# Delta rule: the norm's scaling on ScalarE, its epsilon on GpSimd, its root at the end of the unit

### Which function is being tuned?

```python
S = S * alpha_t[..., None, None]
kv = jnp.einsum('bhk,bhkv->bhv', k_t, S)
S = S + jnp.einsum('bhk,bhv->bhkv', k_t, (v_t - kv) * beta_t[..., None])
o_t = jnp.einsum('bhk,bhkv->bhv', q_t, S)
...
var = jnp.mean(jnp.square(o), axis=-1, keepdims=True)
o = o * lax.rsqrt(var + EPS) * norm_w
o = o * (z * jax.nn.sigmoid(z))
out = jnp.einsum('btv,hv->bth', o.reshape(b_, t_, VAL_DIM), out_w)
```

### What does the change do?

ScalarE's squares take the scale 128^-0.5, so their sums are means. GpSimd adds epsilon in place of VectorE. The root of unit u stands at the end of unit u behind the decay products (`gammas`, `fades`), where it had stood near the start of unit u+1. ScalarE scales the result in four activations at the start of unit u+1 in place of VectorE's one multiplication.

```diff
@@ gdn_act
     def squares(u):
         act.wait_ge(s["O"], u + 1)
         for j in range(G):
-            ins = act.activation(k.On[:, j * DK:(j + 1) * DK], ps[0:T, 6, j * DK:(j + 1) * DK], ACT.Square,
+            ins = act.activation(k.On[:, j * DK:(j + 1) * DK], ps[0:T, 6, j * DK:(j + 1) * DK], ACT.Square, scale=DK ** -0.5,
                                  accum_out=k.var_eps[:, j:j + 1])
         ins.then_inc(s["squares"], 1)
+
+    def scale_out(u):
+        act.wait_ge(s["o_rstd"], u + 1)
+        for j in range(G):
+            ins = act.activation(k.On[:, j * DK:(j + 1) * DK], ps[0:T, 6, j * DK:(j + 1) * DK], ACT.Copy, scale=k.rstd[:, j:j + 1])
+        ins.then_inc(s["On"], 1)
...
     for u in range(UNITS - AHEAD):
         a = u + AHEAD
+        if u:
+            scale_out(u - 1)
         keys(a, 0)
         solve(u, "A")
...
     for u in range(UNITS - AHEAD, UNITS):
         more = is_unit(u + 1)
+        scale_out(u - 1)
         solve(u, "A")
...
-    for part in (1, 0, 2, 3, 4):
+    cross_head_act(act, k, s, 0, 1)
+    scale_out(UNITS - 1)
+    for part in (0, 2, 3, 4):
         cross_head_act(act, k, s, 0, part)
@@ gdn_dve
     def tail(u, slot):
         g = u % NG
-        if slot == 1:
-            dve.wait_ge(s["squares"], u + 1)
-            dve.tensor_scalar(k.var_eps[:, :], k.var_eps[:, :], 1.0 / DK, 1e-6, ALU.mult, ALU.add).then_inc(s["o_var"], 1)
-        elif slot == 2:
-            dve.wait_ge(s["o_rstd"], u + 1)
-            dve.tensor_tensor(four(k.On), four(ps[0:T, 6, 0:G * DK]), k.rstd[:, :].unsqueeze(2).to_broadcast([T, G, DK]),
-                              ALU.mult).then_inc(s["On"], 1)
-        elif slot == 3:
+        if slot == 3:
...
     for u in range(UNITS - AHEAD):
-        if u:
-            tail(u - 1, 1)
-            tail(u - 1, 2)
...
     for u in range(UNITS - AHEAD, UNITS):
-        tail(u - 1, 1)
-        tail(u - 1, 2)
...
-    for slot in range(6):
+    for slot in (3, 5):
@@ gdn_pool
     def root(u):
+        pool.wait_ge(s["squares"], u + 1)
+        pool.tensor_scalar(k.var_eps[:, :], k.var_eps[:, :], 1e-6, None, ALU.add).then_inc(s["o_var"], 1)
         pool.wait_ge(s["o_var"], u + 1)
         pool.tensor_tensor(k.rstd[:, :], k.var_eps[:, :], k.minus_half[:, :], ALU.pow).then_inc(s["o_rstd"], 1)
...
         if u:
             sums(u + AHEAD)
-            root(u - 1)
         if h2 is not None:
             join(pool, k, s, h2, 0)
         gammas(u + AHEAD)
@@
         if is_unit(u + AHEAD + 1):
             fades(u + AHEAD + 1)
+        root(u)
     for u in range(UNITS - AHEAD, UNITS):
         h3, h2 = head_due(u, 3), head_due(u, 2)
-        root(u - 1)
+        if u > UNITS - AHEAD:
+            root(u - 1)
```

### Where does the old version spend its time?

One profiled execution on the slowest core, in us unless ns is written; L12 is line 12 of the kernel. 1 busy time (PEld: TensorE's weight loads), 2 busy tenths in 40 slices (PEclk: granted clock), 3 DMA queues, 4 the chain that ended last, 5 costly groups with the idle time before them and its releaser, 6 DMA issues.

```text
span 1914.9 us, 39982 instructions
## 1 busy us (share of the span) xinstructions
PE 1837.5 (96%) x15048; PEld 1331.2 (70%) x15048; DVE 1221.8 (64%) x3371; ACT 681.2 (36%) x1755; POOL 696.3 (36%) x726
## 2 busy tenths in 40 slices
PE   7799999999899999999999999999999999999999
PEld 4466766776676666666445766666659979889698
DVE  6878888878766776777766766767655334234332
ACT  4223333333334555555000355565642211121211
POOL 4634443444215676666000166666634000000000
PEclk9889999999999999999999999999999999999999
DMA  5111101110103010010000000100030000000000
GB/s 186 29 22 21 31 15 28 23 25 14 23 15 124 25 37 25 26 37 20 1 1 1 10 20 20 29 20 20 20 144 34 1 10 1 10 1 1 10 1 10
DMA packets 94591, 52.22 MB, mean 27 GB/s; under 512 B 77256, under 2 KB 86336, under 8 KB 93632
## 3 DMA queue, kind: packets, MB, share of 16 engines
q1 hardware_dynamic: 94400, 49.65, 9.8%
HBM read 44.18 MB, written 5.45 MB: 26 GB/s over the span
## 4 chain that ended last, share of the span: by engine, by line
PE 68%; issue 2%; DVE 2%; ACT 1%; POOL 1%; DVEq 0%; ACTq 0%; POOLq 0%
PE ps L2534 18%; PE ps L1517 6%; PE ps L2406 5%; PE ps L2065 5%; PE ps L1539 5%; PE ps L1555 4%; PE ps L1594 4%; PE ps L1573 4%; PE ps L2612 3%; PE ps L1660 2%; PE ps L1526 2%; PE ps L1605 1%; PE ps L1581 1%; PE ps L1642 1%; PE ps L556 1%
## 5 line engine op out<-in xcount | busy, mean ns | idle before, releaser
L1978 POOL TENSOR_TENSOR h_w<-h_w 125x336 int32<-125x336 int32 x384 | 335.9, 904 | 210.8 <-ACT h_w L1759 210.7
L1863 DVE CUSTOM_DVE_ANT_0 h_w<-ps,h_w 112x375 f32<-112x375 f32 x512 | 263.4, 544 | 0.8 <-issue 0.5
L903 DVE SCALAR_TENSOR_TENSOR big_b<-ps,taps,big_b 128x444 f32<-128x444 f32 (+2 forms) x288 | 193.9, 673 | 34.3 <-ACT big_b L790 15.6
L1759 ACT ACTIVATE h_w<-ps 125x336 f32<-125x336 f32 x512 | 197.7, 468 | 21.7 <-PE ps L1539 21.7
L272 POOL TENSOR_TENSOR rstd<-var_eps,minus_half 112x4 f32<-112x4 f32 x12 | 12.2, 1015 | 408.0 <-DVE var_eps L259 408.0
L1539 PEld LDWEIGHTS ps<-h_w 32*125 32x125 f32 x3072 | 96.0, 183 | 62.3 <-issue 61.5
L1539 PE MATMUL ps<-h_w 32*125 32x112 f32 x3072 | 118.0, 282 | 8.0 <-DVE h_w L1863 5.6
L1872 DVE TENSOR_TENSOR h_w<-h_w,ps 128x112 f32<-128x112 f32 x128 | 34.7, 271 | 141.6 <-PE ps L1526 141.6
L1517 PE MATMUL ps<-h_w 32*112 32x375 f32 x1024 | 121.1, 519 | 0.8 <-DVE h_w L1863 0.8
L2065 PE MATMUL ps<-expert_w,big_a 128*112 128x512 f32 x256 | 114.1, 597 | 0.0
L556 PE MATMUL ps<-h_w,w 128*128 128x448 f32 x256 | 109.6, 552 | 4.6 <-ACT h_w L812 4.6
(11 more groups left out here) (357 smaller groups left out, 3852.7 us busy)
## 6 DMA issues: line engine op xcount, KB each, us to landing
h_w<-in_h SPq DMA_DIRECT2D x2, 4096.0 KB, 16.8
kq_w<-in_ctxT SPq DMA_DIRECT2D x16, 375.0 KB, 3.2
h_w<-in_ctxT SPq DMA_DIRECT2D x16, 375.0 KB, 3.3
h_w<-in_mask SPq DMA_DIRECT2D x16, 164.1 KB, 3.3
kq_w<-in_kq_w SPq DMA_DIRECT2D x8, 256.0 KB, 3.4
w<-in_vz_w SPq DMA_DIRECT2D x8, 256.0 KB, 3.5
blocks<-h_w SPq DMA_DIRECT2D x128, 12.2 KB
expert_w<-in_expert_w SPq DMA_DIRECT2D x1, 2048.0 KB
```

What stands on the lines that cost most here:

```text
L903: dve.scalar_tensor_tensor(p3(dst)[:, :, i:], p3(ps[:, bank, 0:GT])[:, :, 0:T - i], k.taps[:, h, n, TAPS - 1 - i:TAPS - i], p3(dst)[:, :, ...
L1759: act.activation(k.PTx[(4 * Q + r) % RING], ps[0:CK, turned_bank(Q, r), 0:NC * T], ACT.Exp).then_inc(s["exp"], 1)
L1863: dve.tensor_tensor_reduce(k.masked[r % 2], ps[0:T, score_bank(Q, r), 0:S2], k.mask_add[n % 2], -1.0, 3.0e38, ALU.add, ALU.min, k.neg_max[ ...
L1978: pool.tensor_tensor(P.bitcast(I32), P.bitcast(I32), k.mask_I[n % 2], ALU.mult).then_inc(s["weights"], 1)
```

### How fast was the old version?

| | before |
|---|---|
| median of 3 runs | 1917.11 us (1915.36 to 1921.35) |
| the profiled execution's own time | 1916.25 us |
| its span in the profile | 1914.9 us |
| mean granted TensorE clock | 0.988 |
| TensorE busy over the span | 1837.5 us (96%) |
| VectorE, ScalarE, GpSimd busy | 1221.8, 681.2, 696.3 us |
| 90 to 490 us (units with `keys`): TensorE, VectorE, ScalarE, GpSimd busy | 380.97, 330.09, 130.29, 173.20 of 400 us |
| 490 to 590 us (mostly the last units): the same | 88.38, 65.10, 32.65, 17.88 of 100 us |

### What happened to the run time?

Faster: a run takes 0.86% less time than it did.

The changed kernel took 1900.3 us (median of 4 runs, 1900.0 to 1901.45) against 1916.91 us (4 runs) for the kernel before: a ratio of 0.9914 with a 95% interval of 0.9899 to 0.9929, or 16.6 us less by the medians.

The account below looks back on a forecast made before the run. TensorE was taken to set the pace in the delta-rule stage, almost always busy. From 1917.1 us, less 13 us of waits and 2 us of clock dips, plus 3 us in the last units: 1905 us, range 1898 to 1912 us.

Parts of the forecast that it names:

- The direct gain: Units behind a batch of inversion rows: about 1.85 of 2.76 us of TensorE waiting back, seven units, about 13 us.
- The clock: TensorE's clock dips after such gaps, as at the 3.75 us output product: may give back another 2 us.
- The cost in the last eight units: Longer chain through GpSimd's addition and ScalarE's scaling: 0.5 us in each of six to eight units, about 3 us.
- The rival, 1934 us: ScalarE holds next taps and copy A behind the root: 1 us per 32 units, less 15 us; slower, chance 0.05.

### Why was the prediction right, and which of its terms were off?

The forecast was 1905 us with a range of 1898 to 1912 us; 1900.3 us was measured. The direction and the mechanism were right. Of the terms one was right in size, two were not, and one cost and one gain were left out.

**Main cause.** The delta rule runs as 32 units, and six of them (1, 5, 9, 13, 17 and 21) follow a batch of nine inversion rows on VectorE. The time goes down because VectorE, which comes late out of this batch, no longer stalls there for the root and no longer multiplies. With the change in those six units alone the kernel took 1896.7 us, no more than with the change in all 32 (1900.3 us). The six units became 17.3 us shorter, and that has two parts.

The first is VectorE's own time: 1.67 us in each of units 9 and 13, which no clock drop disturbs in either kernel (18.65 to 16.98 us). VectorE reaches the gated tile's place in its order that much sooner: the products with the convolution's taps that stand just ahead of it start 8.52 us and not 10.19 us behind the unit's first square. Units 5, 17 and 21 have the same 1.67 us: without a drop, which the kernel with its gaps filled shows, they took 18.63 to 18.66 us before. In unit 1 it is 2.23 us (19.86 us by the same kernel, 17.63 us after). Together this is 10.6 us.

The other 6.7 us are TensorE's clock: before, it fell to half, the lower of its two levels of 1.2 and 2.4 GHz, after such waits in units 1, 5, 17 and 21, and after the change in unit 17 alone. That the drops come from the gaps is shown, not only argued: the kernel before, with useless products in the gaps and every wait of VectorE kept, took 1904.7 us, and its clock was 1.00 from 105 to 568 us. Its six units were 8.4 us shorter for that; the drop that the change left in unit 17 costs 1.6 us of this.

The Trainium skill's page "TensorE: Matmul & The Clock Gate" (Part 1) says that TensorE's array clock has two states, 1.2 and 2.4 GHz, and that recent activity decides between them. The traces agree: the granted clock is 0.50 in every drop and 1.00 between them, and filling the gaps removes the drops.

**The direct gain, forecast at 13 us.** It was 10.6 us. Seven units were counted, and there are six; the seventh wait for the gated tile in the rows before is one of 0.4 us in another unit. And of 1.85 us per unit 1.67 us came in five of them. VectorE was to gain 1.12 + 0.69 = 1.81 us and its small addition, and it gained 1.67 us; the remaining wait for the gated tile is 1.23 us and not 0.9 us. Both relieved items were needed. With the addition and the stall gone and the multiplication still on VectorE, a unit without a drop took 17.45 us (1.20 us less than 18.65 us); the multiplication gave the other 0.47 us. The root came 5.7 us sooner (1.6 us and not 7.3 us behind the unit's first square), not some 7 us, and that was early enough.

**The clock, forecast at 2 us.** This is the term that was mis-sized most. It gave 6.7 us in the six units, 1.8 us of the 3.1 us in unit 26 (with its wait filled and all else as before, that unit took 13.33 us and not 15.09 us), and most likely the last 0.8 us of the span (a drop at 906 us before that isn't there after). The prediction had the row that priced it: an output product of 3.75 us, against 1.98 us at full clock in units 9 and 13. One such row was charged for all, though four of six units had a drop, two of them of 6.8 us. The size of this term also varies from run to run: the profiled run of the kernel before has a mean clock of 0.988, as high as in any of its runs whose clock is on record, while others have 0.984 and take about 1920 us.

**The cost in the last eight units, forecast at 3 us.** It was 3.0 us: the chain is longer, by 0.51 us in each of four units, by 0.36 and 0.60 us in two. The addition on GpSimd takes 0.23 us against 0.16 us on VectorE, and the scaling 1.14 us against 0.69 us. In unit 26 the opposite happened. There a product of GpSimd that joins the inverted blocks (L528, 2.85 us) stands just before the root. Before, it began 1.3 us behind the first square:

```profile
518.40 2.85 POOL L528 TENSOR_TENSOR w<-w 128x1372 f32<-128x1372 f32 x1 [9.95 <-issue]
521.21 1.01 POOL L1118 TENSOR_TENSOR rstd<-var_eps,minus_half 112x4 f32<-112x4 f32 x1
523.00 0.60 PE L679 MATMUL ps<-ident,xn 112*128 112x112 f32 x4 [2.38 <-DVE xn L966]
```

After, it begins 1.2 us ahead of the first square:

```profile
501.10 2.89 POOL L528 TENSOR_TENSOR w<-w 128x1372 f32<-128x1372 f32 x1 [7.63 <-issue]
502.26 0.28 ACT L829 ACTIVATE xn<-ps 112x128 f32<-112x128 f32 x1 [0.33 <-PE ps L668]
504.38 1.04 POOL L1119 TENSOR_TENSOR rstd<-var_eps,minus_half 112x4 f32<-112x4 f32 x1
506.65 0.60 PE L679 MATMUL ps<-ident,xn 112*128 112x112 f32 x4 [0.88 <-ACT xn L836]
```

TensorE waits 0.88 us where it waited 2.38 us, and no drop follows. In both kernels that scale on ScalarE everywhere this unit takes 11.94 or 11.95 us, in the kernel before and the two others that let VectorE multiply there, with no useless products in the gap, 14.96 to 15.33 us. That a VectorE that is through with its rows sooner also lets the join start sooner is the likely reason; no run shows it apart. The prediction had no such gain.

**A cost that wasn't forecast.** Units 3, 11, 15, 19 and 23 each take 0.47 or 0.48 us more; with the small gain of unit 7 taken off, that is 2.3 us. This is the mechanism that the prediction had named as its strongest rival, ScalarE holding the next taps behind the root. In the first 24 units it acts only where GpSimd's second join product delays the root, in every fourth unit. Unit 15 after the change:

```profile
330.33 2.90 POOL L528 TENSOR_TENSOR w<-w 128x1372 f32<-128x1372 f32 x1 [0.96 <-DVE w L540]
335.41 1.04 POOL L1119 TENSOR_TENSOR rstd<-var_eps,minus_half 112x4 f32<-112x4 f32 x1
336.48 1.14 ACT L836 ACTIVATE xn<-ps,rstd 112x128 f32<-112x128 f32 x4 [0.82 <-POOL rstd L1119]
337.50 0.65 ACT L790 ACTIVATE big_b<-ps,taps 128x448 f32<-128x448 f32 x1
338.18 2.10 DVE L914 SCALAR_TENSOR_TENSOR big_b<-ps,taps,big_b 128x444 f32<-128x444 f32 x3 [2.27 <-ACT big_b L790]
340.93 1.98 PE L686 MATMUL ps<-gdn_out_w,big_b 128*112 128x256 f32 x8 [0.35 <-DVE big_b L976]
```

**The rival, 1934 us.** It charged 1 us in each of the 32 units for that hold. It needs the root to be late: with the scaling on ScalarE and the root and the addition left where they were, the kernel took 1931.6 us, ratio 1.0061 (1.0045 to 1.0077). The number is near the rival's by another sum, though. In the profiled run, 16.0 us longer than the kernel before, the hold cost 1.1 us in each of five units and 0.55 us in one, 6.1 us; the six units behind the batches took 7.3 us more, each with a clock drop of 6.8 us; the units from 25 on took 0.9 us less; and 3.8 us came behind the delta rule, where that run has three drops and the kernel before one. The even units up to 22 kept their 15.28 us. The early root is what makes the scaling on ScalarE pay; neither half is worth what both are, since the early root and the addition on GpSimd without the scaling on ScalarE took 1907.7 us.

The sum as measured: 10.6 + 6.7 us in the six units, 3.1 us in unit 26, less 3.0 and 2.3 us, and 0.2 us ahead of the first unit, is 15.3 us, and with 0.8 us of the rest it is the 16.1 us of the spans. The forecast was a gain of 12 us. It came within its range because its errors were of both signs: 2.4 us too much for the direct gain and 2.3 us of a cost left out, against 4.7 us too little for the clock in the six units and the 3.1 us of unit 26.

### What carries over to other kernels?

Before an operation is moved to an engine with idle time, look at what it waits for: an in-order engine passes that wait on to all that stands behind it, so the input has to be made early first. Price a wait of TensorE by the rows behind it too, since a gap of one or two microseconds can be followed by several microseconds at half clock. And where a wait shows in a few units only, try the change in those units alone: here that took 1896.7 us against 1900.3 us. It gives up the 3.1 us of unit 26, and the change in the six units and in unit 26 together was not run.

### What did the runs show of the hardware that wasn't expected?

Gaps of TensorE of less than 2 us were followed by half clock. In the kernel before, waits of 1.05 and 1.71 us within 5 us were followed by a drop of 3.4 or 6.8 us in four of six units and by none in two, though all six have the same waits. With the single wait of 1.71 us left, four of six units had a drop of 3.4 us; with one of 1.23 us, one in six, both with the change everywhere and with it in the six units alone; with waits of 1.53 and 0.90 us, all six, each of 6.8 us. These counts are of one profiled run each. In these units a drop of 3.4 us made the unit 1.5 to 1.7 us longer, and one of 6.8 us 2.4 to 2.7 us. The same kernel also changed from run to run: of the nine runs with the scaling alone on ScalarE, eight took 1929.5 to 1932.5 us, and one 1920.09 us with a mean clock of 0.989 against 0.981. What decides whether a given gap is followed by a drop stays open.
